# A second tile of each macro gathered row by row, and a new order of the first loads, in a two-layer graph network on one core

## The chip, the cores and the metric

The kernel runs on one core of a Trainium2 chip. The metric is the device time of one execution, in microseconds (us). The kernel before took 7877.71 us (median of three runs, 7875.16 to 7878.12). The profiled execution, from which every row below is read, took 7873.27 us.

## What is computed

A node table x of 12,500 rows by 128 is updated by two layers over the same 400,000 edges. The edges are sorted by destination, and their sources are random.

```python
edge_index = jnp.stack([src, dst])
h = jnp.maximum(_layernorm(x, axis=-1), 0.0)
x = x + _L0_gnn_ref(h, edge_index, edge_weight, W, b)     # sum of weight * h[src] per dst, then @ W.T + b
h = jnp.maximum(_layernorm(x, axis=-1), 0.0)
x = x + _L1_gnn_ref(h, edge_attr_4, edge_attr_8, ...)     # h @ W_up, per-edge MLP weights, products, sum per dst, @ W_out
```

## The kernel before, in words

**Tiling.** 128 edges are a tile, 5 tiles (`G`) an item, 5 items (`BODY`) a body, and 5 bodies (`CH`) a macro of 125 tiles. 25 macros (`M`) are one layer, 3,125 tiles. `m` counts macros, `c` bodies in a macro, `j` items in a body, `k` tiles in an item. The layer's rows are read from a table in device memory: `h0_table` in layer 0, `up_table` in layer 1.

**The gather.** For each tile GpSimd (POOL) issues one indirect DMA (L464) that fetches 128 rows of 512 bytes by the node numbers in `picks`. The tile buffer `rows` has 25 slots, so a ring of five items; POOL waits for `picks_ready` (ScalarE, ACT, has copied the item's node numbers) and for `used` (five items back has been consumed). One tile in each macro but the first, the last of item 4 of body 0, isn't gathered by POOL: SyncE (SP) fetches it with 128 single-row DMAs into a slot of its own, 16 rows after each of its two stores in bodies 1 to 4 (`far_rows`, L350 to L359). For eight rows at a time it loads eight node numbers into registers (L355, with a range check on each), and issues eight DMAs (L359). POOL's loop over macros starts at 1, and leaves that tile out there.

**Layer 0, an item.** TensorE (PE) waits for the five tiles and multiplies them with the edge weights placed by destination (L1157); VectorE (DVE) adds the sums to `agg` (L838) and makes the weights of the next item (`hot`, L854). At items 1 and 4 of each body (`STEPS[0]`) comes a `step`, which turns 128 finished nodes into rows of the second table: ACT copies the sums (L484), PE does the linear layer (L1096, L1097) and a transpose (L1091), DVE the residual and the statistics, ACT the square root (L588), PE the product L1102, ACT the copy `up_rows` and the normalised rows (L591). SP stores both results. ACT's order in `walk_body` is, for each item: the step where there is one, a wait for the item's rows (`wait_rows`), and `copy_picks` for the same item of the next body. In body 1 it copies the turned edge data of the next macro.

**Edge data.** SP loads `raw_ends` (sources and destinations of a macro, 125 by 128) in body 0 of each macro for the next one; its row gather reads the node numbers from it.

**Before layer 0.** SP loads x in four parts (`X_PARTS`, groups 0-1, 2-5, 6-9, 10-13 of seven 128-row blocks, L298), its tail (L301), edge data (L315) and 48 small weight loads (L321); then it stores each normalised group to `h0_table` as it is ready (L325, 14 stores) and waits for them (L328). ACT issues four loads of `dst`: one of the first node of each partition's share, two of bounds of items (625 single numbers each, L489, L490), and one of all of it (`d1`, L492). DVE first runs `vote_bounds` (L722 to L740): it waits for the bounds, has PE turn them (L1020 to L1024), and derives two votes from them. Then it takes statistics of the x groups in order (`row_stats`, L703 to L710), with `compare` (needs `d1`, L745) after group 1 and `vote_order` and `judge` later. ACT normalises the groups (L503). POOL's first gather waits until all of `h0_table` is stored.

The lines that set POOL's tiles, and its skip:

```python
far = static and j == FAR_ITEM and k == G - 1
if far and not isinstance(m, int):
    continue
pool.indirect_dma_start(out=rows[:, slot(c, j, k), :], ..., in_=L.table[:, :], ...)
```

Of the kernel before, what the change touches and what calls it, by code (L numbers as in the profile page):

```python
# [6 lines left out]
P = 128  # L7
G = 5
W = 64
# [16 lines left out]
def build_gnn(nc, x, src, dst, ea4, ea8, ew, W0, b, Wus, Wuv, A1, b1, A2, b2, A3, Wos, Wov, out):  # L26
# [41 lines left out]
    with ExitStack() as ctx:  # L68
# [8 lines left out]
        agg = agg_all[:, P:P + 2 * NODES]  # L77
        rows = sb("rows", [P, SLOTS + 1, P])
        scratch = sb("scratch", [P, 2816])
# [37 lines left out]

        FAR_ITEM, FAR_ROWS, FAR_GATHERED = BODY - 1, P // (CH - 1), 16
        slot = lambda c, j, k: G * j + k + (isinstance(c, int) and c == 0 and j == FAR_ITEM and k >= GROUPS[1][0])

        d1 = rows[:, :, :].rearrange("p s d -> p (s d)")[:, 0:C1].bitcast(i32)
# [47 lines left out]
        bounds_in = sem("bounds_in")  # L169
        bounds_f_set = sem("bounds_f_set")  # L170
        bounds_turned = sem("bounds_turned")
        fallen = sem("fallen")
# [25 lines left out]
        class Layer:  # L198

            def __init__(self, n):  # L200
# [16 lines left out]
                self.far_in = s("far_in")  # L217
                self.far_first = s("far_first")
                self.walked = s("walked")
                if n == 0:  # L220
# [15 lines left out]
            def landed(self, p, m, c, j):  # L236
                if j < BODY - 1:
                    return 16 * G * (p * NBODY + m * CH + c) + 16 * G
                return p * 16 * (G * NBODY - M) + m * 16 * (G * CH - 1) + 16 * G * c + 16 * (G - 1)

            def wait_rows(self, eng, p, m, c, j):
                eng.wait_ge(self.land[j], self.landed(p, m, c, j))
                if isinstance(c, int) and c == 0 and j == BODY - 1:
                    eng.wait_ge(self.far_first, 16 * (p + 1))
                    eng.wait_ge(self.far_in, 16 * P * (p * (M - 1) + m))

            def item_used(self, p, seq):
# [45 lines left out]
        def _(sp):  # L293
            rows_of = lambda table, t: table[ds(t * GW, GW), :].rearrange("(b p) d -> p b d", p=P)
            cut = lambda ap: ap.rearrange("p (b d) -> p b d", d=P)
            for i, (a, z) in enumerate(X_PARTS):
                to = min(z * GB, NB - 1)
                sp.dma_start(cut(arena[:, a * GW:to * P]),  # L298
                             x[a * GW:to * P, :].rearrange("(b p) d -> p b d", p=P)).then_inc(x_in[i], 16)
# [52 lines left out]
            def far_rows(L, m, at):  # L352

                for r in range(at, at + FAR_GATHERED // 2, FAR_GATHERED // 2):
                    loads, nodes = nc.values_load_multi_w_load_instructions(  # L355
                        raw_ends[G * BODY - 1:G * BODY, 0, r:r + FAR_GATHERED // 2], [mybir.EngineType.SP],
                        min_val=0, max_val=N - 1)
                    for i, node in enumerate(nodes):
                        sp.dma_start(rows[r + i:r + i + 1, SLOTS, :], L.table[ds(node, 1), :]).then_inc(L.far_in, 16)  # L359

            def store_body(L, p, n, macro=None, prep=None, far=None):
                steps = STEPS[L.n]
                for q, j in enumerate(steps):
# [9 lines left out]
                    if far is not None:  # L373
# [4 lines left out]
                        for h in range(2):  # L378
                            far_rows(L, m, FAR_ROWS * (c - 1) + FAR_ROWS // 2 * q + FAR_GATHERED // 2 * h)
                    if prep is not None and q == 0:  # L380
                        load_edges(L, prep, macro)
                        if L.n == 1:
                            load_feats(L, macro, 0, 2)
                    elif prep is not None and L.n == 1:
                        load_feats(L, macro, 2, 2 * PAIRS)

            def walk(L):
                with sp.Fori(0, passes) as p:
# [4 lines left out]
                    with sp.Fori(0, M - 1) as m:  # L393
                        store_body(L, p, m * CH, m + 1, L.preps_before(p) + m + 1)
# [3 lines left out]
                    store_body(L, p, n, 0, L.preps_before(p) + M)  # L398
                    with sp.Fori(1, CH - 2) as c:
# [31 lines left out]
        def _(pool):  # L431
# [10 lines left out]
            for L in layers:  # L442
# [5 lines left out]
                with pool.Fori(0, passes) as p:  # L448
                    after(pool, pool_turn, table_ready, L.n + 1)

                    def gather_body(m, c):
                        n = m * CH + c
                        static = isinstance(c, int)
                        for j in range(BODY):
# [5 lines left out]
                            for k in range(G):  # L460
                                far = static and j == FAR_ITEM and k == G - 1
                                if far and not isinstance(m, int):
                                    continue
                                pool.indirect_dma_start(  # L464
                                    out=rows[:, slot(c, j, k), :], out_offset=None, in_=L.table[:, :],
                                    in_offset=bass.IndirectOffsetOnAxis(ap=picks[:, G * j + k:G * j + k + 1], axis=0),
                                ).then_inc(L.far_first if far else L.land[j], 16)

# [13 lines left out]
        def _(act):  # L482
            def copy(to, of, **k):
# [6 lines left out]
            act.dma_start(raw_bounds[:, 1, :], bounds[:, :, G * P - 1],  # L490
                          allow_slow_non_contiguous=True).then_inc(bounds_in, 16)
            act.dma_start(d1, dst.rearrange("(r c) -> r c", r=P)).then_inc(order_in, 16)  # L492
            act.dma_start(w_t[:, :], W0).then_inc(w_t_in, 16)
# [100 lines left out]
            for L in layers:  # L594
# [4 lines left out]
                with act.Fori(0, passes) as p:  # L599
# [19 lines left out]

                    def walk_body(m, c, turns=False):  # L620
                        n = m * CH + c
                        now = done + 6 + 9 * n
                        for j in range(BODY):
# [30 lines left out]

                    with act.Fori(0, M) as m:
                        walk_body(m, 0)
                        walk_body(m, 1, turns=True)
                        tables_stand(L, p, m + 1)
                        with act.Fori(2, CH) as c:
                            walk_body(m, c)  # L660
                    if L.n == 1:
# [18 lines left out]
        def _(dve):  # L680
# [40 lines left out]
            def vote_bounds():  # L721
# [291 lines left out]
        def _(pe):  # L1013
# [99 lines left out]
            for L in layers:  # L1113
# [4 lines left out]
                with pe.Fori(0, passes) as p:  # L1118
# [22 lines left out]
                    def walk_body(m, c, turns=False):  # L1141
                        n = m * CH + c
                        now = done + 6 + 9 * n
                        for j in range(BODY):
                            seq = n * BODY + j
                            third = THIRD[j]
                            if L.n == 0:
# [8 lines left out]
                                for t in range(G):  # L1156
                                    last = mm(b_sums[j][:, 0:W], rows[:, slot(c, j, t), :], hot[:, third, t, :],  # L1157
                                              start=t == 0, stop=t == G - 1)
# [84 lines left out]
```

## Time and profile before

| | |
|---|---|
| median of three runs | 7877.71 us |
| the profiled execution | 7873.27 us |
| its span, first to last instruction | 7871.5 us |
| busy: PE / DVE / ACT / POOL | 72% / 51% / 41% / 75% |
| POOL, layer 0, first to last gather | 90.20 to 3966.06 us |
| POOL, layer 1, first to last gather | 3984.07 to 7857.06 us |

A row of the page's group list gives line, engine, operation, what is written and read, the count, then busy time in us and mean ns of one, and after the second bar the idle time just before them and what ended it. POOL's indirect gathers are its only large work, and it has 25% of the span in which nothing is recorded as busy; how that share is to be read is told from the timeline.

### The profile page before, as it was taken

What the parts mean: (1) busy time and instruction counts of PE and PEld (TensorE: products, weight loads), DVE (VectorE), ACT (ScalarE), POOL (GpSimd) and SP (SyncE); (2) the same over time, 40 slices, a digit from 0 to 9 for tenths busy, and PEclk for the clock granted to TensorE, in tenths of its full rate; (3) what the DMA queues carried; (4) which work ended last, traced back from release to release, by engine and by line L of the source; (5) the groups of instructions that cost most, each with busy time, mean ns of one, the idle gap of its engine ahead of it and who ended that gap; (6) DMA issues with size and microseconds to landing.
All of it is one profiled execution on the core that took longest, in us unless ns stands there. A gap on an engine that the chain in (4) does not pass through costs nothing.

```text
span 7871.5 us, 194968 instructions
## 1 busy us (share of the span) xinstructions
PE 5683.4 (72%) x29983; PEld 4913.7 (62%) x29983; DVE 3993.9 (51%) x13894; ACT 3229.7 (41%) x10347; POOL 5876.0 (75%) x6217
## 2 busy tenths in 40 slices
PE   3555555555555555555589899889999988998899
PEld 2444444444444444444477778778877877877787
DVE  5333333333333333333356667666666766666666
ACT  2111111111111111111157677667767776777677
POOL 4777777777777777777777777777777777777777
PEclk9999999999999999999999999999999999999999
DMA  4222222222222222222222222222222222222222
GB/s 109 63 63 63 63 63 64 63 63 63 64 63 62 64 63 62 63 64 63 63 68 68 72 68 68 71 69 68 68 73 67 68 67 73 68 66 71 70 67 70
DMA packets 461950, 528.76 MB, mean 67 GB/s; under 512 B 189579, under 2 KB 355749, under 8 KB 461100
## 3 DMA queue, kind: packets, MB, share of 16 engines
q0 software_dynamic: 199120, 407.74, 19.9%
q1 hardware_dynamic: 260432, 113.36, 5.3%
q14 instruction: 714, 5.85, 0.2%
q10 hardware_dynamic: 1676, 1.67, 0.1%
q8 instruction: 8, 0.13, 0.0%
HBM read 466.38 MB, written 55.88 MB: 66 GB/s over the span
## 4 chain that ended last, share of the span: by engine, by line
POOL 33%; issue 29%; PE 15%; SPq 14%; ACT 3%; DMA 2%; POOLq 1%; DVE 1%; ACTq 1%; DVEq 0%
POOL rows L464 33%; SPq L359 6%; PE bank L1169 5%; SPq L355 5%; PE bank L1084 3%; PE bank L1067 2%; PE bank L1073 2%; ACT arena L484 2%; SPq L366 2%; PE bank L1047 1%; POOLq L258 1%; PE bank L1059 1%; DMA rows<-up_table,picks 1%; SPq L350 1%; ACTq L484 1%
## 5 line engine op out<-in xcount | busy, mean ns | idle before, releaser
L464 POOL DMA_INDIRECT rows<-h_table,picks x3101 | 2931.9, 945 | 1023.0 <-issue 1019.6
L464 POOL DMA_INDIRECT rows<-up_table,picks x3101 | 2926.5, 944 | 958.3 <-issue 909.9
L1157 PE MATMUL bank<-hot,rows 128*128 128x64 f32 x6250 | 1441.7, 419 | 946.7 <-DMA rows<-h_table,picks 946.7
L1157 PEld LDWEIGHTS bank<-hot,rows 128*128 128x128 f32 x6250 | 1382.7, 330 | 1007.1 <-issue 763.1
L1169 PEld LDWEIGHTS bank<-hot,scratch 128*128 128x128 f32 x12500 | 1654.0, 201 | 300.9 <-DVE scratch L939 160.4
L484 ACT ACTIVATE arena<-rows,arena 128x128 f32<-128x128 f32 x6250 | 1783.0, 363 | 36.6 <-issue 13.9
L1169 PE MATMUL bank<-hot,scratch 128*128 128x64 f32 x12500 | 1632.6, 280 | 100.8 <-DVE scratch L939 100.5
L838 DVE TENSOR_TENSOR agg<-bank,agg 128x64 f32 x626 | 141.0, 225 | 1878.2 <-PE bank L1157 1763.5
L1084 PE MATMUL bank<-a_pair,scratch 128*128 128x256 f32 (+1 forms) x3756 | 1002.7, 378 | 0.0
L484 ACT ACTIVATE picks<-src_t 128x5 int32 (+1 forms) x1255 | 257.4, 206 | 1727.0 <-DMA rows<-h_table,picks 1481.5
L925 DVE TENSOR_REDUCE arena<-arena 128x64 f32<-128x192 f32 x1250 | 533.0, 426 | 809.9 <-ACT arena L484 803.3
L854 DVE TENSOR_SCALAR hot<-iota_free,dst_t,w_edge 128x64 f32<-128x64 f32 x3130 | 784.4, 338 | 113.8 <-issue 69.9
L936 DVE TENSOR_TENSOR scratch<-arena,bank 128x384 f32<-128x384 f32 x1250 | 806.2, 645 | 8.1 <-issue 4.3
L914 DVE TENSOR_TENSOR arena<-rows,bank 128x128 f32<-128x128 f32 x2500 | 683.2, 315 | 52.7 <-DMA rows<-up_table,picks 43.3
L559 ACT ACTIVATE arena<-bank,b_col 128x480 f32 (+1 forms) x504 | 561.1, 1114 | 304.5 <-PE bank L1067 299.4
L1067 PE MATMUL bank<-arena,a_blocks 128*128 (+1 forms) x2016 | 551.3, 398 | 181.3 <-ACT scratch L568 176.8
L1084 PEld LDWEIGHTS bank<-a_pair,scratch 128*128 128x128 f32 x3756 | 648.6, 200 | 36.4
L1073 PE MATMUL bank<-arena,a_pair 128*128 (+1 forms) x1254 | 567.5, 536 | 28.7 <-ACT arena L559 10.3
L1096 PE MATMUL bank<-w_t,scratch 128*128 128x128 f32 x502 | 199.6, 501 | 457.4 <-ACT scratch L484 457.4
L484 ACT ACTIVATE scratch<-agg 128x128 f32 (+1 forms) x502 | 181.3, 361 | 842.1 <-DVE agg L838 767.3
L1067 PEld LDWEIGHTS bank<-arena,a_blocks 128*128 128x128 f32 x2016 | 369.3, 204 | 227.4 <-issue 141.5
L1102 PE MATMUL bank<-w_up,scratch 128*128 128x128 f32 x504 | 193.1, 487 | 359.1 <-DVE scratch L861 353.5
(128 smaller groups left out, 4086.2 us busy)
## 6 DMA issues: line engine op xcount, KB each, us to landing
rows<-h_table,picks POOLq DMA_INDIRECT x3101, 2.8
rows<-up_table,picks POOLq DMA_INDIRECT x3101
rows<-h_table SPq DMA_DIRECT2D x3072, 0.5 KB
rows<-up_table SPq DMA_DIRECT2D x3072, 0.5 KB
up_table<-scratch SPq DMA_DIRECT2D x252, 64.0 KB
x_table<-scratch SPq DMA_DIRECT2D x251, 64.0 KB
scratch<-x_table SPq DMA_DIRECT2D x251, 64.0 KB
out_dram<-arena SPq DMA_DIRECT2D x251, 64.0 KB
```

Of the source, the lines that this page charges most:

```text
L464: pool.indirect_dma_start(out=rows[:, slot(c, j, k), :], out_offset=None, in_=L.table[:, :], in_offset=bass.IndirectOffsetOnAxis(ap=picks[ ...
L484: return nc.scalar.activation(to, of, ACT.Copy, **k)
L559: nc.scalar.activation(hid1[:, ds((n % 2) * BODY * PAIRS, BODY * PAIRS), :].rearrange("p q (b e) -> p e b q", e=NE8) [:, 2 * r:2 * r + 2], ...
L854: last = v.tensor_scalar(hot[:, THIRD[j], t, :], iota_free[:, :], dst_t[:, ds(col + t, 1)], w_edge[:, ds(col + t, 1)], ALU.is_equal, ALU.mult)
L914: last = v.tensor_tensor(scaled[g][:, :, :, 5 + i, :].rearrange("p c k u -> p k c u"), rows[:, slot(c, j, a):slot(c, j, z - 1) + 1, :].rea ...
L925: v.tensor_reduce(scaled[g][:, 0, :, 4, :], scaled[g][:, 1, :, 5:8, :].rearrange("p k i u -> p k u i"), axis=AX.X, op=ALU.add).then_inc(L. ...
L936: v.tensor_tensor(msg[g][:, :, 1:4, :], four[:, :, 1:4, :], wts[:, 0].unsqueeze(2).to_broadcast([P, 2 * (z - a), 3, MUL]), ALU.mult)
L1067: last = mm(to_bank[:, 16 * BODY * PAIRS * i:16 * BODY * PAIRS * (i + 1)], a1_blocks[:, 2 * r + i, :], ef_t[:, :, ds((n % (2 * CH)) * BODY ...
L1073: mm(b_mlp[:, 0:PAIRS * P].rearrange("p (q e) -> p q e", q=PAIRS), a2_pair[:, :], hid1[:, ds((n % 2) * BODY * PAIRS + PAIRS * j, PAIRS), : ...
L1084: last = mm(to[:, :, 64 * (2 * q - a):64 * (2 * q - a + k)], hid2[:, THIRD[j], q, :], a3_pair[:, :].rearrange("p (h x) -> p h x", h=2)[:, ...
L1157: last = mm(b_sums[j][:, 0:W], rows[:, slot(c, j, t), :], hot[:, third, t, :], start=t == 0, stop=t == G - 1)
L1169: last = mm(b_sums[j][:, W * half:W * (half + 1)], msg[g][:, 2 * k + half, :, :].rearrange("p c u -> p (c u)"), hot[:, third, a + k, :], s ...
```

## The change

Four edits, in the words of the diff. In layer 0 a second tile of each macro but the first (the last of item 3 of body 0, `ACT_ITEM`) is fetched by ACT row by row, and POOL leaves it out: ACT issues 8 rows after item 0, 16 after item 2 and 8 after item 3 of bodies 1 to 4, into a 27th slot. ACT's loop over layer 0 is written out for all five bodies in these macros, with the last macro apart. SP's load of new edge data waits until ACT has read its node numbers (`act_far_read`). Both row gathers load node numbers without range checks; the other register loads keep theirs. SP issues parts 1 to 3 of x after ACT has issued its three small loads (`bounds_issued`). `vote_bounds` is cut in two: what needs PE's turned bounds (`vote_spans`) runs after the statistics of x group 0.

```diff
-        rows = sb("rows", [P, SLOTS + 1, P])
+        rows = sb("rows", [P, SLOTS + 2, P])
...
+        ACT_ITEM, ACT_ROWS = FAR_ITEM - 1, {0: 8, 2: 16, 3: 8}
+        row_slot = lambda c, j, k: (SLOTS + 1 if isinstance(c, int) and c == 0 and j == ACT_ITEM and k == G - 1
+                                    else slot(c, j, k))
...
             def wait_rows(self, eng, p, m, c, j):
...
+                if isinstance(c, int) and c == 0 and j == ACT_ITEM and self.n == 0:
+                    eng.wait_ge(self.act_far_first, 16 * (p + 1))
+                    eng.wait_ge(self.act_far_in, 16 * P * (p * (M - 1) + m))
...
             for i, (a, z) in enumerate(X_PARTS):
+                if i == 1:
+                    sp.wait_ge(bounds_issued, 1)
...
                         raw_ends[G * BODY - 1:G * BODY, 0, r:r + FAR_GATHERED // 2], [mybir.EngineType.SP],
-                        min_val=0, max_val=N - 1)
+                        min_val=0, max_val=N - 1, skip_runtime_bounds_check_because="src names nodes")
...
                     if prep is not None and q == 0:
+                        if L.n == 0 and far_read is not None:
+                            after(sp, sp_turn, L.act_far_read, far_read)
                         load_edges(L, prep, macro)
...
+                                act_far = static and L.n == 0 and j == ACT_ITEM and k == G - 1
-                                if far and not isinstance(m, int):
+                                if (far or act_far) and not isinstance(m, int):
                                     continue
...
+            act.sem_inc(bounds_issued, 1)
             act.dma_start(d1, dst.rearrange("(r c) -> r c", r=P)).then_inc(order_in, 16)
...
+                    def far_rows(m, at, count):
+                        for r in range(at, at + count, 8):
+                            loads, nodes = nc.values_load_multi_w_load_instructions(
+                                raw_ends[G * ACT_ITEM + G - 1:G * ACT_ITEM + G, 0, r:r + 8],
+                                [mybir.EngineType.Activation], min_val=0, max_val=N - 1,
+                                skip_runtime_bounds_check_because="src names nodes")
+                            for i, node in enumerate(nodes):
+                                act.dma_start(rows[r + i:r + i + 1, SLOTS + 1, :], L.table[ds(node, 1), :]
+                                              ).then_inc(L.act_far_in, 16)
...
                             copy_picks(L, j, n + 1)
+                            if far and j in ACT_ROWS:
+                                if (c, j) == (1, 0):
+                                    after(act, act_turn, L.meta_in, 16 * 3 * (L.preps_before(p) + m + 2))
+                                    after(act, act_turn, L.used, L.item_used(p, IM * m + ACT_ITEM))
+                                far_rows(m, FAR_ROWS * (c - 1) + sum(ACT_ROWS[i] for i in ACT_ROWS if i < j), ACT_ROWS[j])
+                                if (c, j) == (CH - 1, 3):
+                                    act.sem_inc(L.act_far_read, 1)
...
                 v.tensor_scalar(ends[:, 0:1], base_f[:, 1:2], float(P - W), None, ALU.subtract)
+
+            def vote_spans():
+
                 dve.wait_ge(bounds_turned, 1)
...
                     if t:
                         row_scales(t - 1, GB * (t - 1))
+                    if t == 0:
+                        vote_spans()
```

## Rows read from the trace of the kernel before

**Rows 1.** The page's group list: gathers of layer 0, ACT's copies of node numbers.
```profile
L464 POOL DMA_INDIRECT rows<-h_table,picks x3101 | 2931.9, 945 | 1023.0 <-issue 1019.6
...
L484 ACT ACTIVATE picks<-src_t 128x5 int32 (+1 forms) x1255 | 257.4, 206 | 1727.0 <-DMA rows<-h_table,picks 1481.5
```
**Rows 2.** Timeline of POOL: start us, us, engine, line, operation; [idle before].
```profile
90.20 1.15 POOL L464 DMA_INDIRECT rows<-h_table,picks  x1 [78.01 <-issue]
...
3966.06 0.94 POOL L464 DMA_INDIRECT rows<-h_table,picks  x1 [0.30 <-issue]
...
3984.07 1.03 POOL L464 DMA_INDIRECT rows<-up_table,picks  x1 [10.82 <-issue]
...
7857.06 0.94 POOL L464 DMA_INDIRECT rows<-up_table,picks  x1 [0.30 <-issue]
```
**Rows 3.** Waits, whole run: us in total, times, longest us.
```profile
PE bank L1157 <- DMA rows<-h_table,picks: 946.7, 325, 10.6
...
POOL rows L464 <- DVE scratch L939: 38.0, 117, 1.5
```
**Rows 4.** Lines L355, L359 in layer 0: duration ns min/median/max, first and last start.
```profile
L355 SPq FUSED_REGOPS  x2936: 147/147/163, 303.8 to 3825.7; - x196
...
L359 SPq DMA_DIRECT2D rows<-h_table x2943: 224/228/319, 300.1 to 3829.0; - x197
```
**Rows 5.** Chain of work that ended last, SP in layer 1: start us, us, what.
```profile
4687.93 0.23 SPq L359
4688.34 0.23 SPq L359
...
4689.84 0.80 SPq L355
...
4788.07 2.44 issue
```
**Rows 6.** Line L628, ACT's own register load, in layer 0.
```profile
L628 ACTq TENSOR_LOAD <-block_i x232: 273/278/288, 306.2 to 3884.1; - x116
```
**Rows 7.** Timeline of DVE, then ACT: one step of layer 0.
```profile
317.98 0.23 DVE L838 TENSOR_TENSOR agg<-bank,agg 128x64 f32 x1 [2.71 <-PE bank L1157]
...
324.14 0.48 ACT L591 ACTIVATE scratch<-scratch,scales 128x128 f32<-128x128 f32 x1
```
**Rows 8.** Timeline of PE: three successive steps while layer 0 catches up.
```profile
109.96 0.80 PE L1096 MATMUL bank<-w_t,scratch 128*128 128x128 f32 x2 [9.60 <-ACT scratch L484]
...
122.53 0.80 PE L1096 MATMUL bank<-w_t,scratch 128*128 128x128 f32 x2 [2.04 <-ACT scratch L484]
...
135.95 0.80 PE L1096 MATMUL bank<-w_t,scratch 128*128 128x128 f32 x2 [1.94 <-ACT scratch L484]
```
**Rows 9.** Timelines of ACT, then SP: issues before layer 0.
```profile
2.27 6.16 ACTq L490 DMA_DIRECT2D scratch<-in_dst_dram  x1
...
0.81 21.50 SPq L298 DMA_DIRECT2D arena<-in_x_dram  x4
...
32.72 0.27 SPq L315 DMA_DIRECT2D raw_ends<-in_src_dram  x1
...
55.41 30.85 SPq L325 DMA_DIRECT2D h_table<-agg  x14
```
**Rows 10.** Timelines of DVE and ACT before layer 0: bounds, first statistics, last normalisation.
```profile
26.42 0.47 DVE L724 TENSOR_SCALAR base_f<-scratch 1x625 f32<-1x625 int32 x1 [22.63 <-DMA scratch<-in_dst_dram]
...
34.27 1.45 DVE L703 BATCH_NORM_STATS2 stats<-arena 128x6 f32<-128x128 f32 x7
...
80.40 5.47 ACT L503 ACTIVATE agg<-arena,scales 128x128 f32<-128x128 f32 x14
```
**Rows 11.** Queues (packets, MB, share of 16 engines) between 12 and 14 us.
```profile
q1 hardware_dynamic: 118, 0.23, 58.9%
q10 hardware_dynamic: 606, 0.00, 18.6%
```
**Rows 12.** A stretch: us, busy us (count) by engine, clock, DMA share, GB/s.
```profile
58.00:61.00 3.00, 0.00 (x0) 0.00 (x0) 2.61 (x20) 3.00 (x10) 0.00 (x0) 1.00 1.01 283
```

More of the change, by code:

```diff
@@ L118, in build_gnn @@
         FAR_ITEM, FAR_ROWS, FAR_GATHERED = BODY - 1, P // (CH - 1), 16
+        ACT_ITEM, ACT_ROWS = FAR_ITEM - 1, {0: 8, 2: 16, 3: 8}
+        assert sum(ACT_ROWS.values()) == FAR_ROWS
         slot = lambda c, j, k: G * j + k + (isinstance(c, int) and c == 0 and j == FAR_ITEM and k >= GROUPS[1][0])
+        row_slot = lambda c, j, k: (SLOTS + 1 if isinstance(c, int) and c == 0 and j == ACT_ITEM and k == G - 1
+                                    else slot(c, j, k))
         d1 = rows[:, :, :].rearrange("p s d -> p (s d)")[:, 0:C1].bitcast(i32)
@@ L170, in build_gnn @@
         bounds_f_set = sem("bounds_f_set")
+        bounds_issued = sem("bounds_issued")
         bounds_turned = sem("bounds_turned")
@@ L218, in __init__ @@
                 self.far_first = s("far_first")
+                if n == 0:
+                    self.act_far_in = s("act_far_in")
+                    self.act_far_first = s("act_far_first")
+                    self.act_far_read = s("act_far_read")
                 self.walked = s("walked")
@@ L236, in landed @@
             def landed(self, p, m, c, j):
-                if j < BODY - 1:
+                if j < BODY - 1 - (self.n == 0):
                     return 16 * G * (p * NBODY + m * CH + c) + 16 * G
@@ L356, in far_rows, with store_body @@
                         raw_ends[G * BODY - 1:G * BODY, 0, r:r + FAR_GATHERED // 2], [mybir.EngineType.SP],
-                        min_val=0, max_val=N - 1)
+                        min_val=0, max_val=N - 1, skip_runtime_bounds_check_because="src names nodes")
                     for i, node in enumerate(nodes):
                         sp.dma_start(rows[r + i:r + i + 1, SLOTS, :], L.table[ds(node, 1), :]).then_inc(L.far_in, 16)
-            def store_body(L, p, n, macro=None, prep=None, far=None):
+            def store_body(L, p, n, macro=None, prep=None, far=None, far_read=None):
                 steps = STEPS[L.n]
@@ L393, in walk @@
                     with sp.Fori(0, M - 1) as m:
-                        store_body(L, p, m * CH, m + 1, L.preps_before(p) + m + 1)
+                        store_body(L, p, m * CH, m + 1, L.preps_before(p) + m + 1, far_read=p * (M - 1) + m)
                         for c in range(1, CH):
@@ L397, in walk @@
                     n = (M - 1) * CH
-                    store_body(L, p, n, 0, L.preps_before(p) + M)
+                    store_body(L, p, n, 0, L.preps_before(p) + M, far_read=p * (M - 1) + M - 1)
                     with sp.Fori(1, CH - 2) as c:
@@ L461, in gather_body @@
                                 far = static and j == FAR_ITEM and k == G - 1
-                                if far and not isinstance(m, int):
+                                act_far = static and L.n == 0 and j == ACT_ITEM and k == G - 1
+                                if (far or act_far) and not isinstance(m, int):
                                     continue
                                 pool.indirect_dma_start(
-                                    out=rows[:, slot(c, j, k), :], out_offset=None, in_=L.table[:, :],
+                                    out=rows[:, row_slot(c, j, k) if L.n == 0 else slot(c, j, k), :], out_offset=None, in_=L.table[:, :],
                                     in_offset=bass.IndirectOffsetOnAxis(ap=picks[:, G * j + k:G * j + k + 1], axis=0),
-                                ).then_inc(L.far_first if far else L.land[j], 16)
+                                ).then_inc(L.far_first if far else L.act_far_first if act_far else L.land[j], 16)
                     gather_body(0, 0)
@@ L618, in _, with walk_body @@
                         silu_hidden2(L, 0, done + 4)
-                    def walk_body(m, c, turns=False):
+                    def far_rows(m, at, count):
[7 more added lines that the diff above has]
+                                              ).then_inc(L.act_far_in, 16)
+                    def walk_body(m, c, turns=False, far=False):
                         n = m * CH + c
@@ L653, in walk_body @@
                                         copy_turned(L, p, m + 1, r)
-                    with act.Fori(0, M) as m:
+                    with act.Fori(0, M - 1 if L.n == 0 else M) as m:
                         walk_body(m, 0)
-                        walk_body(m, 1, turns=True)
+                        walk_body(m, 1, turns=True, far=L.n == 0)
                         tables_stand(L, p, m + 1)
+                        if L.n == 0:
+                            for c in range(2, CH):
+                                walk_body(m, c, far=True)
+                        else:
+                            with act.Fori(2, CH) as c:
+                                walk_body(m, c)
+                    if L.n == 0:
+                        walk_body(M - 1, 0)
+                        walk_body(M - 1, 1, turns=True)
+                        tables_stand(L, p, M)
                         with act.Fori(2, CH) as c:
-                            walk_body(m, c)
+                            walk_body(M - 1, c)
                     if L.n == 1:
@@ L1156, in walk_body @@
                                 for t in range(G):
-                                    last = mm(b_sums[j][:, 0:W], rows[:, slot(c, j, t), :], hot[:, third, t, :],
+                                    last = mm(b_sums[j][:, 0:W], rows[:, row_slot(c, j, t), :], hot[:, third, t, :],
                                               start=t == 0, stop=t == G - 1)
```

## Prediction

> **What bounds the kernel now.** I read the page's group list first, then POOL's timeline at the ends of both layers, then the list of waits, then the rows of the two engines that the change loads. The list gives POOL's gathers 945 ns each, and behind the bar 1,023 us of idle time whose releaser is "issue" [rows 1]: that is no wait for data but the time between one gather and the next. The reader should therefore take POOL's rate from starts. Layer 0 has 3,101 gathers between 90.20 and 3966.06 us, so 3,875.86 / 3,100 = 1.2503 us each; layer 1 has 3,101 between 3984.07 and 7857.06, so 1.2494 us each [rows 2]. The steady spacing leaves no room for stalls: POOL sets the pace of both layers from the first gather to the last, and what lies outside is 90.2 us ahead, about 17 us between the layers and about 13 us behind. The waits agree: PE waits 947 us in layer 0 for gathered rows, while POOL waits 38 us in all for DVE, of which 117 ordinary gaps of 0.30 us are 35 [rows 3].
>
> So an edit counts if it takes a gather from POOL, or moves POOL's first gather, and as long as no other engine's round gets longer than POOL's.
>
> **The gathers.** Macros 1 to 24 of layer 0 lose one of their 124 gathers each: 24 x 1.2503 = 30.0 us. A macro's POOL round goes from 155.04 to 153.79 us. The whole gain hangs on ACT, which now issues 128 single-row DMAs per macro.
>
> **What ACT pays.** The trace of before has no row DMA on ACT. The nearest is SP's: 228 ns in the issue itself [rows 4], 0.41 us from row to row, and a load of eight numbers takes up to 0.80 us [rows 5]. Without checks a block of eight is then 0.8 + 8 x 0.41 = 4.1 us. ACT's own sequencer appears with a register load, of one number, at 278 ns [rows 6], no slower in kind than SP's load of eight. A body gets four blocks.
>
> A step holds ACT from the end of DVE's addition (317.98 + 0.23 = 318.21) until its last activation is under way at 324.14: 5.93 us, nearly all of it waiting for PE and DVE [rows 7]. Late or not, that chain takes as long. Two steps and five copies of picks at 0.206 us each [rows 1] make 12.9 us, so a body with rows is 12.9 + 4 x 4.1 = 29.3 us against POOL's 25 x 1.2503 = 31.26. Body 0 has no rows. There the engines catch up: at the start of layer 0 two successive step distances were 12.57 and 13.42 us, together 26.0, the second partly waiting for rows [rows 8], so this is a high bound. One more term: SP, whose macro is a long written-out sequence, stands 2.44 us at the branch back, with nothing to wait for [rows 5]; ACT's macro becomes such a sequence, so I add 2.5, and 1.0 for the turned copies. ACT's round is 4 x 29.3 + 26.0 + 3.5 = 146.7 us, 7 us inside POOL's 153.79. In the form to keep, with b for a block: 81.1 + 16 b. It reaches POOL's round at b = 4.54, that is 0.47 us per row, and the old round at b = 4.62, 0.48 us per row.
>
> Within a body ACT does run late: 16 rows and 8 rows take 12.3 us between items 2 and 4, where items come every 6.25. Queued behind them are ACT's next picks and the step of item 4; PE's linear layer and item 4's products wait for that step, and DVE is held in it. POOL feels this only through `used` and `picks_ready`, which it needs for an item five back: four items or 25 us, less some 3 us of landing and 2.4 of products. A lateness of 6 to 10 us is covered. If the cover goes, POOL stalls once per macro by the excess of the round.
>
> The far end for a row: ACT's second load of bounds held it for 6.16 us, 625 numbers of 4 bytes, while SP's four issues of x took 21.50 [rows 9], so an issue on ACT can be much longer than 228 ns when the two issue together. If two sequencers simply take turns at 228 ns, a row costs 0.456 while both issue, b = 4.45 and the round 152.3 us, still inside. I take 0.41 to 0.456, since SP's row DMAs are the same instruction with the same 512 bytes, and nothing fills the queues in layer 0 as x did. The Trainium skill, page Perfetto Trace Analysis, section DMA Instruction — HWDGE, says that two issuing sequencers share one descriptor generator, which is locked for each DMA. The long issues before layer 0 agree with it; the trace of before doesn't show what it does to single rows. By that rule the round is the 152.3 us just named.
>
> **Range checks.** SP loses eight times a 147 ns register operation [rows 4] with its assertion and gaps, some 2.1 us per block in both layers. POOL hides it all: its waits that end at DVE are worth at most 3 us beyond ordinary gaps [rows 3]. I cost it at 0, between 0 and -3. It isn't idle, though: SP's two blocks per half body took about 12.4 us and its stores 3 of the 15.6 available.
>
> **The added waits.** SP's wait for `act_far_read` stands ahead of the edge loads of body 0; behind it are those loads and the next stores. ACT's signal comes in item 3 of body 4, three items or 18.7 us earlier. PE's and ACT's wait at item 3 of body 0 comes five items, 31 us, after the last row is issued. Both cost 0.
>
> **Ahead of layer 0.** POOL's first gather at 90.20 follows the last store to `h0_table`, issued after ACT's last normalisation at 80.40 + 5.47 = 85.87 [rows 2, 10]: 4.3 us later. DVE begins the statistics at 34.27, since the bounds land only at 26.4 and PE then turns them [rows 10]. Two edits act here. Running group 0's statistics while PE turns saves their 2.3 us by itself. And the bounds no longer share the queues with parts 1 to 3 of x: in the 2 us where x was thin (118 packets) 606 packets of ACT's queue passed [rows 11], so some 1,400 need about 5 us. I expect them at 10 to 14 us, and DVE's and ACT's chain 14 to 18 us earlier. That can't all count, because SP reaches the stores only at 55.41, after x, and weight loads that run from 32.72 [rows 9]. Fourteen stores of 448 KB at the 283 GB/s of a full stretch [rows 12] are 1.62 us each, 22.7 in all, so they end at 78.1 at the earliest and POOL begins at about 82 to 83. SP's x issue starts some 2 us later than now at first, and as long as the queues are full it ends about when it does now. So -7 us. The bounds: -10 if x ends 2 us sooner, -2 if the small loads are issued as slowly as now (until 8.43) and x, the weights and the stores all move back by 6; +2 if x also loses bandwidth.
>
> The weights are needed only after that; they stay hidden.
>
> **The sum.** Against the profiled execution: 7873.27 - 30.0 - 7.0 = 7836.3 us. That execution is 4.4 us below the median of the runs, so the forecast for the median is 7877.71 - 37 = 7840.7 us.
>
> **The rivals.**
> - *ACT's round becomes the longer one.* It decides at 0.48 us per row. For it: nothing has been issued beside SP's rows yet, and issues got long where both issued [rows 9]. Against it: the margin of 7 us per macro, and rows 4 to 6. At 0.55 us per row b is 5.2, the round 164.3, and 24 x (164.3 - 155.04) - 7 = +215 us: 8093 us. If the checks should stay in the code on ACT, b = 6.2 and it would be worse, some 8480.
> - *The gathers get slower by what they lose in number.* POOL's DMAs, SP's rows and ACT's rows share 16 DMA engines; 1% on 1.2503 us, 12 ns, takes the 30 us back, leaving the start: 7871 us. Against it: layer 0 and layer 1 differ by 0.9 ns per gather though their other traffic differs.
> - *The start moves, or not, as said above*: 7848 us without any gain there; this lies in the range.
>
> **How the numbers follow.** Forecast with its range for the start: 0.83. ACT's round, with the checks: 0.11. Slower gathers, or rounds that just meet: 0.06. The range holds the first case: 7877.71 - 30 - 10 = 7838 to 7877.71 - 30 + 2 = 7850, and 5 us either way for spread between executions (the runs span 3 us, and the profiled one is 4.4 off): 7833 to 7855. The cases outside it hold 0.17. A measurement of this kernel can tell 0.2%, 16 us, from no change; the gathers alone are 30. So faster 0.83, same 0.06, slower 0.11.
>
> **What would show it.** Right: POOL with 3,077 gathers in layer 0, still 1.25 us apart, no waits on PE or ACT's picks; ACT's rows 0.41 to 0.46 us apart; a first gather at 81 to 85 us; layer 1 as long as before. Wrong: POOL idle before body 0 or 1 of each macro, released by ACT's picks or by L1157; ACT rows over 0.48 us apart; a first gather at 88 or later.

## The result

The changed kernel took 7831.61 us (median of five runs, 7830.72 to 7834.70) beside 7877.71 us before: ratio 0.9943, 95% interval 0.9932 to 0.9954, so -46.1 us. Forecast were 7840.7 us and -37, between 7833 and 7855. The direction is right; the time lies 1.4 us below the range. Measured again on two chips (e15 and e17, below), the change gave -43.8 and -45.2 us. The profiled execution took 7830.88 us, its span is 7829.1: 42.4 us shorter than before, and there the spans can be compared part by part.

**After, the page's group list** (answers to [rows 1]):

```profile
L482 POOL DMA_INDIRECT rows<-h_table,picks x3077 | 2907.3, 945 | 1006.1 <-issue 990.0
...
L502 ACT ACTIVATE picks<-src_t 128x5 int32 (+1 forms) x1255 | 250.3, 205 | 1478.8 <-issue 852.6
...
L1148 PE MATMUL bank<-w_t,scratch 128*128 128x128 f32 x502 | 199.7, 501 | 886.7 <-ACT scratch L502 886.7
```

POOL has its 24 gathers fewer, at the same 945 ns. ACT's picks now wait more for ACT itself ("issue", 853 of 1,479 us) than for rows, and PE's linear layer waits 887 us for ACT. Its row before:

```profile
L1096 PE MATMUL bank<-w_t,scratch 128*128 128x128 f32 x502 | 199.6, 501 | 457.4 <-ACT scratch L484 457.4
```

So ACT is late in the bodies with rows, as forecast, and the ring hides it.

**After, POOL's timeline at the ends of the layers** (answers to [rows 2]):

```profile
80.42 1.15 POOL L482 DMA_INDIRECT rows<-h_table,picks  x1 [68.24 <-issue]
...
3924.70 0.96 POOL L482 DMA_INDIRECT rows<-h_table,picks  x1 [0.30 <-issue]
3942.58 1.03 POOL L482 DMA_INDIRECT rows<-up_table,picks  x1 [10.68 <-issue]
...
7814.83 0.95 POOL L482 DMA_INDIRECT rows<-up_table,picks  x1 [0.30 <-issue]
```

| part of the span | before | after | change | forecast |
|---|---|---|---|---|
| to the first gather | 90.20 | 80.42 | -9.8 | -7 |
| layer 0, first to last gather | 3875.86 | 3844.28 | -31.6 | -30.0 |
| between the layers | 18.0 | 17.9 | -0.1 | 0 |
| layer 1, first to last gather | 3872.99 | 3872.25 | -0.7 | 0 |
| after the last gather | 14.5 | 14.3 | -0.2 | 0 |

The sum is -42.4. The other 3.7 us of the medians' -46.1 lie between executions: the profiled one of before is 4.4 us under its median, that of after 0.7. Layer 0's gathers are spaced 3844.28 / 3,076 = 1.2498 us, so POOL still paces it.

**After, the waits, whole run** (answers to [rows 3]):

```profile
PE bank L1209 <- DMA rows<-h_table,picks: 513.9, 212, 16.7
...
POOL rows L482 <- DVE scratch L991: 35.1, 111, 1.6
```

**After, ACT's and SP's row DMAs in layer 0, each line by itself** (duration ns min/median/max; answers to [rows 4]), and between ACT's rows of one block nothing of its other work:

```profile
L647 ACTq DMA_DIRECT2D rows<-h_table x3072: 222/222/520, 120.8 to 3773.1; - x192
...
L374 SPq DMA_DIRECT2D rows<-h_table x3072: 224/228/327, 132.9 to 3788.6; - x192
```

The median equals the least: 222 ns on ACT, and SP's 228 are what they were. By all rows of L647, 384 of the 3,072 take over 300 ns, and each is the first of its eight, behind the register load; the others average 222.7 ns where they overlap a DMA of SP, 222.4 where they don't. From row to row ACT takes 0.378 us in the median, less than the 0.41 to 0.46 expected. The Trainium skill, page Perfetto Trace Analysis, section DMA Instruction — HWDGE, has the generator locked for each DMA; of the turns that I drew from it (0.456 us per row) this trace shows nothing.

**After, ACT's timeline in one body with rows**:

```profile
1546.63 0.21 ACT L502 ACTIVATE picks<-src_t 128x5 int32 x1 [1.28 <-DMA rows<-h_table,picks]
1547.38 7.57 ACTq L647 DMA_DIRECT2D rows<-h_table  x16
1555.23 0.21 ACT L502 ACTIVATE picks<-src_t 128x5 int32 x1 [8.38 <-issue]
1556.13 3.10 ACTq L647 DMA_DIRECT2D rows<-h_table  x8
```

Between the picks, 16 rows hold ACT 1555.23 - 1546.84 = 8.4 us, 4.2 for a block of eight with its load: 4.1 was forecast.

**After, the start: the timelines of DVE, ACT and SP, then the chain of work that ended last** (answers to [rows 9, 10]):

```profile
12.13 0.47 DVE L771 TENSOR_SCALAR base_f<-scratch 1x625 f32<-1x625 int32 x1 [8.33 <-DMA scratch<-in_dst_dram]
...
13.10 1.43 DVE L750 BATCH_NORM_STATS2 stats<-arena 128x6 f32<-128x128 f32 x7
...
18.92 0.17 DVE L779 COPY scratch<-bank 125x13 f32<-125x13 f32 x1 [3.46 <-PE bank L1076]
...
63.80 5.47 ACT L522 ACTIVATE agg<-arena,scales 128x128 f32<-128x128 f32 x14
...
0.81 23.91 SPq L313 DMA_DIRECT2D arena<-in_x_dram  x4
...
31.84 0.27 SPq L330 DMA_DIRECT2D raw_ends<-in_src_dram  x1
...
54.45 19.72 SPq L340 DMA_DIRECT2D h_table<-agg  x14
```
```profile
72.58 6.50 DMA h_table<-agg
79.51 0.91 issue
```

The bounds are there at 12 us instead of 26, DVE starts its statistics at 13.1 instead of 34.3, and ACT's last normalisation ends at 69.3 instead of 85.9. SP goes on to other loads at 31.84 (32.72 before): the wait cost x nothing. Now SP sets the first gather: its weight loads end at 54.4, the 14 stores go out back to back, the last lands at 72.58 + 6.50 = 79.08, and POOL begins 1.3 us later.

### The profile page after: what moved, and what is told of

Read it like the earlier page. It is cut to its first block, busy times and chain, and to the rows that moved or that the text cites. A ratio compares the mean times of both kernels' runs of the same rounds, so it can differ in the third digit from the quotient of the medians.

```text
span 7829.1 us, 192291 instructions
## 1 busy us (share of the span) xinstructions
PE 5663.5 (72%) x29983; PEld 4915.9 (63%) x29983; DVE 4005.7 (51%) x13894; ACT 3228.3 (41%) x10347; POOL 5851.9 (75%) x6193
## 4 chain that ended last, share of the span: by engine, by line
POOL 36%; PE 27%; issue 25%; ACT 4%; ACTq 4%; DMA 3%; POOLq 2%; DVE 1%; DVEq 0%; SPq 0%
POOL rows L482 36%; PE bank L1221 9%; PE bank L1136 5%; PE bank L1125 4%; PE bank L1119 4%; ACT arena L502 2%; DMA rows<-up_table,picks 2%; ACTq L647 2%; PE bank L1099 1%; PE bank L1161 1%; POOLq L271 1%; PE bank L1111 1%; ACTq L502 1%; PE bank L1209 1%; DMA rows<-h_table,picks 1%
## 5 line engine op out<-in xcount | busy, mean ns | idle before, releaser
L1209 PE MATMUL bank<-hot,rows 128*128 128x64 f32 x6250 | 1422.6, 419 | 517.9 <-DMA rows<-h_table,picks 513.9
L1148 PEld LDWEIGHTS bank<-w_t,scratch 128*128 128x128 f32 x502 | 125.7, 311 | 936.4 <-ACT scratch L502 936.4
```

The costliest lines, as they stand in the source:

```text
L1209: last = mm(b_sums[j][:, 0:W], rows[:, row_slot(c, j, t), :], hot[:, third, t, :], start=t == 0, stop=t == G - 1)
```

## The experiments

**Each part alone on the kernel before.** Start edits (`bounds_issued` and `vote_spans`), the gather on ACT with SP's checks kept, SP without checks (every node number is in range, so only the checks go), and the votes' move alone; the edits are shown in short.

```diff
 e1_start     +  if i == 1: sp.wait_ge(bounds_issued, 1)   + act.sem_inc(bounds_issued, 1)   + vote_spans() after group 0
 e2_act       +  all of ACT's gather; the start and SP's range checks as before
 e3_nocheck   +  skip_runtime_bounds_check_because="src names nodes"     (SP's row gather)
 e4_vote      +  vote_spans() after group 0
```

> The kernel before with the two edits of the start alone (parts 1 to 3 of x behind ACT's small loads; the votes on spans after the statistics of group 0). Theory: the edits add up and the start is worth what the first gather moved, 90.20 to 80.42 us: about -9.8 us, first gather at 80 to 81 us, stores to the table back to back from 54 to 55 us. Rival: part of those 9.8 us came from the rest of the change, then the first gather is at 83 us or later.

> The kernel before with ACT's row gather alone; SP keeps its range checks, the start is as before. Theory: POOL's rate is all that counts, 24 gathers of 1.25 us: -30 us, layer 0 from first to last gather about 3845 us, first gather at 90 us. Rival: ACT's rows and SP's checked rows collide at the descriptor generator and at POOL, then less than -25 us, and more gathers that take over 1.26 us than the 161 of the kernel before.

> The kernel before without range checks in SP's row gather, nothing else. Theory: POOL hides SP, 0 us (-3 to 0); SP's blocks of eight shrink from 6.1 to 4.1 us. Rival: SP's lateness was what made 161 gathers of layer 0 take over 1.26 us and cost the 1.6 us by which layer 0 shrank beyond its 24 gathers; then that count falls to about 100 and the time by 2 to 3 us.

> The kernel before with the votes on spans after the statistics of group 0, nothing else; x is issued as before. Theory: DVE's and ACT's chain ahead of layer 0 starts 2.3 us earlier and still ends last: first gather at 88 us, -2.3 us. Rival: the start was already bound by SP's stores, then 90.2 us and no change.

Beside 7876.85 us of before, medians: start 7865.77 (-11.1), ACT's gather 7840.81 (-36.0), no checks 7868.41 (-8.4), votes 7873.47 (-3.4). The first gather comes at 80.70 us with both start edits, at 87.67 with the votes alone and at 90.20 before. But it moves without any edit of the start too: in seven profiles with the old start it lies between 88.31 and 90.20. So the votes bring 0.6 to 2.5 us, and the early bounds the larger part. Slow gathers, over 960 ns, are 65 with ACT's gather against 145 before, so that rival is out; without checks they are 114, and a second profile of before (e12, below) has 122, so those don't follow the checks. Surprising are the checks, forecast at 0, and that the three parts add up to -55.5 and not to -46. Each ratio's interval reaches 0.0009 to 0.0014, 7 to 11 us, either way: that of the votes holds 1, and that without checks ends at it (0.9982 to 1.0000). Sizes of a few us need kernels on one chip whose runs lie apart.

**Is ACT's round where the sum put it?** The checks go back on ACT, in one, two or four of its four blocks per body; the computation is the same in all.

```diff
-                    skip_runtime_bounds_check_because="src names nodes")
+                    skip_runtime_bounds_check_because=None if checked else "src names nodes")
```

> The changed kernel with range checks back on one of ACT's four blocks of eight rows per body (the one after item 0): 2.06 us more per body. By the round of the prediction, 81.1 + 16 b with b = 4.0 as measured, ACT's round goes from 145 to 153.3 us, just inside POOL's 153.7: no change. By the body as the changed kernel's trace has it (ACT idle 1.3 us in a body of 31.3, so 30.0) the round is 154 to 158 us, depending on how fast body 0 catches up: +12 to +96 us. Rival: POOL's ring hides all of it in any case, no change.

> The same with checks on two of four blocks (the 16 rows after item 2): 4.1 us more per body. By the prediction's round 161.6 us: 24 x 7.9 = +188 us. By the body as traced 162 to 166 us: +205 to +290 us. Rival: hidden by the ring, no change.

> The same with checks on all four blocks: 8.2 us more per body. By the prediction's round 178 us: +584 us. By the body as traced 179 to 182.5 us: +600 to +690 us; POOL then stalls in every macro, released by TensorE's products or ACT's picks. Rival: hidden by the ring, no change.

Medians: 7832.83, 7953.71 and 8310.00 us, the last two from two runs each, 21 us apart. One checked block costs nothing, two cost 120.9 us over that, four 477.2. POOL's waits for PE's products, whole run, in the order one, two, four blocks:

```profile
POOL rows L482 <- PE bank L1210: 24.1, 79, 0.3
```
```profile
POOL rows L482 <- PE bank L1210: 147.8, 128, 4.0
```
```profile
POOL rows L482 <- PE bank L1208: 478.0, 81, 8.5
```

With one block all gaps are ordinary (0.3 us); beyond, POOL waits for an item five back, as the rival had it: 47 waits over 0.5 us with two blocks, 107 with four, spread over nearly all macros. The rounds follow: 153.79 + 120.9 / 24 = 158.8 us and 153.79 + 477.2 / 24 = 173.7, so 14.9 for eight more checked blocks per macro, 1.86 each. The traces have the same price: the block after item 0 lasts 3.86 us from its register load to the end of its last issue without checks, 5.73 with them (e6). Straight back to none the round is 158.8 - 8 x 1.86 = 143.9 us, an estimate; forecast were 146.7, and the margin is some 10 us, not 7.

The prediction's sum, 81.1 + 16 b, doesn't fit that in its fixed part. With 4.2 us for a block and 1.86 for the checks of one in four it gives 81.1 + 16 x 4.2 + 4 x 1.86 = 155.7 us, over POOL's 153.79, and yet one checked block cost nothing; 143.9 - 16 x 4.2 leaves 76.7. So the 81.1 is some 4 us too large, and with it the costs expected for two and four blocks (188 and 584 us). Which of its terms is too large isn't shown.

**Where do the checks cost?** SP without checks in one layer only, and the kernel before and the changed one with them.

```diff
 e9_free_l1       skip_runtime_bounds_check_because="src names nodes" if L.n == 1 else None
 e10_free_l0      skip_runtime_bounds_check_because="src names nodes" if L.n == 0 else None
 e11_sp_checked   (changed kernel)  SP's skip_runtime_bounds_check_because taken out
 e12_before       the kernel before, a second profile
```

> The kernel before, with SP's range checks left out in layer 1 only (every node number is in range, so nothing of the computation changes). Theory, SP late in layer 1: with the checks SP has hardly any slack there, POOL stalls for DVE's mix, and the stalls cost several us: 5 to 8 us under the kernel before, and POOL's stalls in layer 1 at 1.5 us or less. Rival, the checks matter in layer 0 only: no change within 2 us.

> The kernel before, with SP's range checks left out in layer 0 only. Theory, SP late in layer 1: 0 to 2 us under the kernel before, with stalls of POOL in layer 1 of 2 to 8 us as before. Rival, the checks matter in layer 0 only: 5 to 8 us under the kernel before.

> The changed kernel with the range checks put back on SP's picks alone, none on ScalarE's. Theory, SP late in layer 1: 5 to 8 us over the changed kernel, so about 7837 to 7840, with POOL stalled in layer 1 for 2 to 7 us. Rival, the checks on SP cost nothing: the changed kernel's time, 7831 to 7833.

> The kernel before once more, for a second profile of layer 1. Theory, SP late in layer 1: stalls of POOL of 2 to 8 us in that layer, at other steps than in the first profile. Rival, no such stalls in general: under 1.5 us.

Beside 7876.42: 7870.28 without checks in layer 1 (-6.1, as expected), 7873.20 without them in layer 0 (-3.2, expected 0 to -2). Both ratios' intervals hold 1 (0.9984 to 1.0002 and 0.9988 to 1.0006). The changed kernel with SP's checks took 7833.24, only 1.6 over the first measurement of the changed kernel, which wasn't taken beside it, where 5 to 8 were expected. POOL's stalls (its waits beyond the ordinary gap) in layer 1 come to 2.3 us in the second profile of before, like the first. So the medians point to layer 1 for the larger part, but don't show it, and the size was open.

**Each part taken out of the changed kernel, all on one chip.**

```diff
 e13_no_act       the changed kernel without ACT's gather
 e14_old_start    the changed kernel without bounds_issued and with the votes in one piece
 e15_after        the changed kernel
 e16_sp_checked   as e11_sp_checked
```

> The changed kernel without ScalarE's gather, that is the kernel before with the start edits and without SP's range checks. Theory A, the parts add up as measured alone (start -11.1, checks -8.4): about 7877 - 19.5 = 7857. Theory B, the parts overlap or their single measurements were too large, and what is over the 30 us of the 24 gathers belongs to ScalarE's gather: 7877 - (46.1 - 36.0) = 7867 at the least gain. By the first gather in the profile of the changed kernel alone (-9.8) and no more: 7867.

> The changed kernel with the start as before, that is ScalarE's gather and no range checks. By the first gather (80.4 against 88 to 90): 8 to 10 us over the changed kernel, about 7840 to 7842. By the sum of the single parts (-36.0 and -8.4): 7833.

> The changed kernel once more, on the chip of the other three: 7831 to 7833, which the three beside it are measured from.

> The changed kernel with SP's range checks again, beside the changed kernel on one chip. If the checks cost in the changed kernel what they cost in the kernel before: 6 to 9 us over it. If they cost there only what the run on another chip gave: 1 to 3 us over it.

| kernel | median, us | runs | part that is out | cost |
|---|---|---|---|---|
| before | 7872.59 | 7868.17 to 7875.26 | all | 43.8 |
| changed | 7828.80 | 7828.29 to 7830.79 | | |
| no ACT gather | 7859.73 | 7858.26 to 7861.16 | 24 gathers | 30.9 |
| old start | 7838.68 | 7836.77 to 7839.58 | start | 9.9 |
| SP's checks back | 7832.70 | 7830.06 to 7842.77 | checks | 3.9 |

30.9 + 9.9 + 3.9 = 44.7, the whole of 43.8 within a microsecond: taken out one by one on one chip, the parts add up. ACT's gather and the start have runs that lie apart from the changed kernel's. With SP's checks back one run of five (7830.06) lies among them, so the 3.9 is the least sure; it falls between the two sizes put down beforehand, 1 to 3 and 6 to 9. Beside before, the kernel without ACT's gather gains 12.9 us, where the start and SP's checks had gained 11.1 + 8.4 = 19.5 alone: these single gains were too large, or they overlap, and no run settles which. The first gathers agree with the start's share:

```profile
89.56 1.15 POOL L479 DMA_INDIRECT rows<-h_table,picks  x1 [77.37 <-issue]
```
```profile
80.53 1.15 POOL L467 DMA_INDIRECT rows<-h_table,picks  x1 [68.34 <-issue]
```

The first is the kernel with the old start, the second the one without ACT's gather, which begins where the changed kernel begins.

**The mechanism of the checks.** Waits in layer 1 (from 3990 to 7810 us), first the kernel before, then the changed kernel with SP's checks, then the changed kernel on the same chip:

```profile
DVE arena L889 <- DMA scratch<-x_table: 115.7, 65, 5.2
PE bank L1169 <- DVE scratch L939: 100.5, 92, 4.5
```
```profile
DVE arena L941 <- DMA scratch<-x_table: 115.8, 64, 4.7
...
PE bank L1221 <- DVE scratch L991: 85.2, 64, 3.6
...
POOL rows L482 <- DVE scratch L991: 42.9, 123, 1.6
```
```profile
PE bank L1221 <- DVE scratch L991: 41.2, 69, 1.1
...
POOL rows L482 <- DVE scratch L991: 35.1, 115, 0.3
```

The first row of the first two is where the checks reach DVE, and it is missing in the third. At each step of layer 1 DVE adds the old rows of the table (L941; L889 before), which SP loads; where SP has checks to do, that load comes late for 64 of 252 steps, 116 us in all, DVE stands in it, and PE behind DVE. All eight profiles with checks in layer 1 have the row, with 94 to 126 us; in the twelve without them it is absent. SP's own waits, from the start of layer 1, with checks and without:

```profile
SPq L272 <- DVE arena L941: 408.0, 78, 25.4
```
```profile
SPq L272 <- DVE arena L941: 1216.8, 192, 23.9
```

SP is ahead of DVE in 192 steps without checks, in 78 with them. Most of the lateness is absorbed; what isn't are single stalls of POOL, seven with together 5.6 us in this profile, none in that of the changed kernel beside it. One of them, and what lay ahead of it (timelines of PE, DVE and POOL, kernel with SP's checks):

```profile
4652.28 1.94 PE L1119 MATMUL bank<-arena,a_blocks 128*128 x4 [2.04 <-ACT scratch L587]
...
4657.67 0.29 DVE L941 SCALAR_TENSOR_TENSOR arena<-bank,scratch 128x128 f32<-128x128 f32 x1 [1.79 <-PE bank L1161]
...
4663.44 0.94 POOL L482 DMA_INDIRECT rows<-up_table,picks  x1 [1.61 <-DVE scratch L991]
```

And stretches of 5 us (busy times by engine, then the granted clock, the DMA share and GB/s), with the checks, then without:

```profile
4650.00:4655.00 5.00, 2.96 (x13) 2.55 (x11) 3.18 (x9) 3.87 (x13) 3.78 (x5) 0.73 0.21 53
4655.00:4660.00 5.00, 5.00 (x23) 4.21 (x22) 2.64 (x10) 2.67 (x10) 3.56 (x5) 0.59 0.21 58
```
```profile
4650.00:4655.00 5.00, 5.00 (x27) 4.49 (x26) 3.65 (x12) 3.26 (x11) 3.78 (x5) 0.69 0.21 53
4655.00:4660.00 5.00, 4.91 (x34) 4.14 (x32) 3.48 (x11) 4.16 (x14) 3.78 (x5) 1.00 0.30 79
```

PE stood for 2.04 us, the granted clock fell to the lower level (1.2 GHz) for most of the next stretch, DVE got its sums late, and POOL stalled. The kernel without checks has the same step with the same 2.04 us and a fall too, though a shorter one (0.69, then 1.00, where the other has 0.73, then 0.59), and there POOL's five gathers take their usual 3.78 us. Its DVE makes that step's addition after 570 gathers of the layer; with SP's checks it comes after 573, 3.7 us later by POOL's pace. This pair alone doesn't part the fall from the lateness. All profiles together tell more. Layer 1 of the changed kernel beside it has 81 falls of the clock and no stall, so a fall alone makes none. The twenty profiles have 40 waits of POOL over 0.5 us in layer 1, 32 in the eight with checks and 8 in the twelve without; the 10 us ahead of 38 of them have a mean granted clock under 0.9, as it is ahead of only 24% of all gathers there. So stalls come with falls, and more often where SP is late; that a fall makes one where the chain is already late fits these rows, but no run took the clock's part away.

From first to last gather, layer 1 took 3872.2 to 3877.7 us in the eight profiles with checks (mean 3874.1) and 3870.3 to 3872.3 in twelve without (mean 3871.4): 2.7 us. Layer 0 shows no such difference: with 3,077 gathers it took 3843.1 us on average in three profiles with SP's checks, 3844.3 in six without any; with 3,101 it took 3875.5 in five with them, 3874.9 in three without. The -3.2 us of the kernel without checks in layer 0 stay unexplained, and so does what the -8.4 without any has beyond 2.7: the profile of that kernel (e3) is 3.2 us shorter than that of before, 1.3 of it ahead of the first gather, where SP fetches no rows.

**More of the start.** The 48 weight loads stand ahead of SP's stores; POOL has nothing to do then.

```diff
-            for to, of in loads:
-                sp.dma_start(to, of).then_inc(w_in, 16)
+            for to, of in loads:
+                pool.dma_start(to, of).then_inc(w_in, 16)
```

> The changed kernel with the 48 weight loads issued by POOL, idle there, instead of by SP ahead of the stores of the normalised table. Theory: the first gather is now bound by SP, which reaches the stores only at 54.45 us and then sends 14 back to back; with SP free at 33 us the stores follow ACT's normalisation, which ends at 69.3 us, and the first gather comes at 73 to 75 us: -6 us against the changed kernel. Rival: POOL's own issues (about 1 us each, 48 of them) or the shared queues hold back the weights, for which TensorE waits, or the stores: first gather at 80 us or later.

> The changed kernel beside the one with POOL's weight loads, on one chip: 7829 to 7833.

> The changed kernel with the 48 weight loads on POOL's queue, beside the changed kernel on one chip. By the first gather (73.9 against 80.4 in the first run): 6 to 7 us under the changed kernel. By the medians of two different chips: 4 to 5 us under it.

First 7827.12 us, then, beside the changed kernel on one chip, 7825.08 (7823.74 to 7826.76) against 7830.91 (7830.05 to 7831.58): -5.8 us, runs apart. It is the fastest version here: ratio to before 0.9935, 0.9921 to 0.9948. SP's timeline and POOL's, with the loads on POOL:

```profile
33.50 36.38 SPq L336 DMA_DIRECT2D h_table<-agg  x14
...
74.17 1.50 POOL L481 DMA_INDIRECT rows<-h_table,picks  x1 [40.19 <-issue]
```

The stores start at 33.50 instead of 54.45 and wait for ACT again; the first gather comes 6.1 us before that of the changed kernel beside it (80.25), and the end 5.8: a microsecond there is one at the end.

## Why the forecast was off

- **The gathers: right.** 24 x 1.2503 = 30.0 us was forecast; taking them back costs 30.9.
- **ACT's round: right that it stays inside POOL's, its fixed part too large.** A block takes 4.2 us where 4.1 was forecast, and the added checks place the round at some 144 us, against 146.7 forecast and POOL's 153.79. The rival's mechanism is there, but later than was said: it stays out at one checked block, where the sum had it in with the measured costs, and is there at two, with the same excess in nearly every macro.
- **The added waits, SP's bandwidth for x and slower gathers: as forecast**, 0. SP's wait cost x nothing, and the spacing did not rise (1.2503 to 1.2498).
- **Ahead of layer 0: the mechanism right, the size short.** -7 was forecast, -9.9 measured by taking it out (-9.8 at the first gather). SP's path was the one that counted, as said. The mis-sized term is "POOL begins at about 82 to 83": the stores were sized at 22.7 us, to 78.1, and I added the 4.3 us that lay before between ACT's end and the first gather. Those 4.3 held the last store's own issue and transfer (3.0 us from 85.90 to its landing), which the 22.7 held already. Measured: 54.45 to 79.08 for stores with landing, 24.6 us, then 1.3; SP also came to the stores 1.0 us sooner than before.
- **Range checks: the step that failed.** "I cost it at 0, between 0 and -3", because POOL's waits at DVE were worth at most 3 us beyond ordinary gaps [rows 3]. Put back into the changed kernel they cost 3.9 us, the least sure of the three costs, and layer 1 is 2.7 us longer with them in the profiles. POOL's waits of one profile bound that profile's stalls (2.3 us in two profiles of before), not those of other executions: kernels with checks in layer 1 had 1.7 to 7.5 us, and their runs spread up to 12.8 us (e2, e16), where the changed kernel's spread is 4.0 or less. The row that would have told it was there: DVE's 116 us of waiting for SP's load. I had read "it isn't idle, though", 15.4 of 15.6 us, as slack enough.
- **The range.** Its low end took the start's -10 and 5 us of spread, but not the -3 that the checks' own line gave; with it the range would have begun at 7830 and held the time. The terms as measured, -30.9 - 9.9 - 3.9, give 7877.71 - 44.7 = 7833.0. So of the 9.1 us by which the forecast fell short, the checks are 3.9, the start 2.9 and the gathers 0.9; for 1.4 no part accounts.

## What to carry to other kernels

An engine that issues DMAs for 15.4 of every 15.6 us is a resource at its limit even if the pacing engine doesn't show it: look for who waits for its loads anywhere in the chain, and give such work a price that varies between executions. A transfer that ends a chain is counted from its issue to its landing once, and a gap read elsewhere is taken apart before it is added. Before an idle engine gets work, put the round as a sum with the unit cost left open, as here in b: a cost added block by block then measures the margin, and shows a fixed part that is too large.

## What the runs showed beside

- The first DMA behind a register load takes 455 to 520 ns on ACT, the next seven 222, so a load costs more than its own time, 0.68 us in the mean on ACT.
- Layer 0's own gathers sometimes take longer: 144 of 3,100 over 960 ns before, 81 of 3,076 after (the first left out), 5.3 and 3.2 us over the median in all. The difference is of the size of the 1.6 us that layer 0 gained beyond 30.0. All gathers of layer 0 but the first, before, then after (duration ns min/median/max):

```profile
L464 POOL DMA_INDIRECT rows<-h_table,picks x3100: 940/944/1020, 91.7 to 3966.1; - x194
```
```profile
L482 POOL DMA_INDIRECT rows<-h_table,picks x3076: 940/944/1020, 81.9 to 3924.7; - x193
```

  Most of the long ones (86 to 95% in the twenty profiles) overlap DVE's work on `hot`, about a third of the others do. The Trainium skill, page SBUF — State Buffer, section SBUF: two separate sides, says that GpSimd is locked out and can't write descriptors while DVE runs a two-port operation. The overlap would fit that; whether the work on `hot` is such an operation no run here shows, and none moved it away.
